# A routed 3x3 convolution on patches: one tap row read from DRAM and two copied inside SBUF, with the gate, routing and normalisation reordered

## The diff under test

The buffer XG now holds whole patches (100 pixels) on each partition. Only the first vertical tap is read from the DRAM windows, in two parts (lots 0 and 1, then lots 2 to 4), in 4 DMAs for each part; the other two taps are copied from it by DMA inside SBUF, shifted by one and two window rows. The ones come from DRAM by two DMAs at the start, not from GpSimd. ScalarE normalises in place of VectorE; the gate sums come from the normalised image by two smaller reductions, and no longer from the windows; logits of group g + 2 are computed during group g; routing precedes the finish of the group before. GpSimd spreads the probabilities (16 for each row, not 128), the finish multiplies in patch order and adds in four strips, the weight ring has 4 places in place of 5, index registers are loaded for each lot, the last lot of a group is turned one step later, and the table of pairs is laid by three engines.

```diff
+PART = (0, 2, 5)
+SPLITS = len(PART) - 1
+PATCH = WIN * WIN
+KEPT = GN * PATCH
+ACT_LAYS, DVE_LAYS = (0, 1, 2, 3), (4, 5, 6, 7)
...
-RING = 5
-
-C_OWN, C_CODE, C_SPAN, C_HOME, C_PAIR, C_END = 0, 256, 264, 520, 720, 780
-
-
-def build(nc, x, wgs, bg, wtab, consts, out):
+RING = 4
+SPREAD = KEEP * KEEP
...
+        def lay_even(e):
+            return (bass.AP(WP, e * E * PAIR, [[E * E * PAIR, KP], [PAIR, E], [1, NW]]),
+                    bass.AP(BLK, e * NW, [[H * W, KP], [0, E], [1, NW]]))
+
+        def lay_odd(e):
+            return (bass.AP(WP, e * PAIR + NW, [[E * E * PAIR, KP], [E * PAIR, E], [1, NW]]),
+                    bass.AP(BLK, e * NW, [[H * W, KP], [0, E], [1, NW]]))
...
             def write_windows(g):
-                u = g % 2
                 sp.wait_ge(windows_ready, g + 1)
                 if g > 1:
-                    sp.wait_ge(taps_loaded[u], 16 * TAPS * (g // 2))
-                sp.dma_start(windows_dram[u].rearrange("(p k) w -> p (k w)", k=NP), WIND[:]
+                    for part in range(SPLITS):
+                        sp.wait_ge(upper_loaded[part][g % 2], 16 * GI * (g // 2))
+                sp.dma_start(windows_dram[g % 2].rearrange("(p k) w -> p (k w)", k=NP), WIND[:]
                              ).then_inc(windows_written, 16)
 
-            def read_patches(g):
+            def read_part(g, part):
                 u = g % 2
+                first, last = PART[part] * LOT, PART[part + 1] * LOT
                 sp.wait_ge(windows_written, 16 * (g + 1))
                 if g > 1:
-                    sp.wait_ge(conv_done, LOTS * (g - 1))
-                for ky in range(TAPS):
-                    rows = bass.AP(XG[u], ky * GN * KROWS, [[ROWS * GN * KROWS, C], [KROWS, GN], [1, KROWS]])
-                    sp.dma_start(rows, windows_dram[u].rearrange("(n j) w -> j n w", j=C)
-                                 [:, :, ky * WIN:ky * WIN + KROWS]).then_inc(taps_loaded[u], 16)
+                    sp.wait_ge(conv_done, LOTS * (g - 2) + PART[part + 1])
+                for b in range(GI):
+                    rows = bass.AP(XG[u], (b * NP + first) * PATCH, [[ROWS * KEPT, C], [PATCH, last - first], [1, PATCH]])
+                    source = windows_dram[u].rearrange("(b n j) w -> b j n w", b=GI, j=C)[b]
+                    sp.dma_start(rows, source[:, first:last]).then_inc(upper_loaded[part][u], 16)
+
+            def shift_part(g, part):
+                u = g % 2
+                first, last = PART[part] * LOT, PART[part + 1] * LOT
+                size = (last - first) * PATCH - (TAPS - 1) * WIN
+                sp.wait_ge(upper_loaded[part][u], 16 * GI * (g // 2 + 1))
+                for ky in range(1, TAPS):
+                    rows = bass.AP(XG[u], ky * KEPT + first * PATCH, [[ROWS * KEPT, C], [NP * PATCH, GI], [1, size]])
+                    source = bass.AP(XG[u], first * PATCH + ky * WIN, [[ROWS * KEPT, C], [NP * PATCH, GI], [1, size]])
+                    sp.dma_start(rows, source).then_inc(lower_loaded[part][u], 16)
 
             def stores(g):
                 for q in range(2):
@@ -134,49 +163,75 @@
                     sp.dma_start(out_rows[g][:, q * HALF:(q + 1) * HALF],
                                  XT[g % XB][:, q * HALF:(q + 1) * HALF]).then_inc(out_stored, 16)
 
-            for g in range(XB):
-                load_x(g)
+            load_x(0)
+            load_x(1)
+            load_x(2)
+            load_x(3)
             write_windows(0)
-            sp.wait_ge(ones_set, 1)
-            read_patches(0)
+            read_part(0, 0)
+            shift_part(0, 0)
+            read_part(0, 1)
+            shift_part(0, 1)
             write_windows(1)
-            sp.wait_ge(ones_set, 2)
+            read_part(1, 0)
+            shift_part(1, 0)
             for g in range(GROUPS):
                 if g + 1 < GROUPS:
-                    read_patches(g + 1)
+                    read_part(g + 1, 1)
+                if g + 1 < GROUPS:
+                    shift_part(g + 1, 1)
+                if g + 2 < GROUPS:
+                    write_windows(g + 2)
                 if g > 0:
                     stores(g - 1)
+                if g + 2 < GROUPS:
+                    read_part(g + 2, 0)
                 if g > 0 and g + XB - 1 < GROUPS:
                     sp.wait_ge(out_stored, 32 * g)
                     load_x(g + XB - 1)
                 if g + 2 < GROUPS:
-                    write_windows(g + 2)
+                    shift_part(g + 2, 0)
...
+            def spread(g):
+                pool.wait_ge(own_ready, g + 1)
+                if g > 0:
+                    pool.wait_ge(spread_ready, g)
+                if g > 2:
+                    pool.wait_ge(out_ready, 2 * (g - 2))
+                span = [CONST[:, C_SPAN + SPREAD * i:C_SPAN + SPREAD * (i + 1)] for i in range(2)]
+                nc.gpsimd.tensor_scalar(PARTS[:, 0:SPREAD], span[0], PTWO[g % 2][:, 0:1], None, ALU.mult)
+                nc.gpsimd.tensor_scalar(PARTS[:, SPREAD:], span[1], PTWO[g % 2][:, 1:2], None, ALU.mult
+                                        ).then_inc(pool_chain, 1)
+                pool.wait_ge(pool_chain, g + 1)
+                nc.gpsimd.tensor_tensor(PBM[g % 3][:], PARTS[:, 0:SPREAD], PARTS[:, SPREAD:], ALU.add
+                                        ).then_inc(spread_ready, 1)
...
-            nc.gpsimd.memset(XG[0][:], 1.0).then_inc(ones_set, 1)
+            def spread(g):
+                pool.wait_ge(own_ready, g + 1)
+                if g > 0:
+                    pool.wait_ge(spread_ready, g)
+                if g > 2:
+                    pool.wait_ge(out_ready, 2 * (g - 2))
+                span = [CONST[:, C_SPAN + SPREAD * i:C_SPAN + SPREAD * (i + 1)] for i in range(2)]
+                nc.gpsimd.tensor_scalar(PARTS[:, 0:SPREAD], span[0], PTWO[g % 2][:, 0:1], None, ALU.mult)
+                nc.gpsimd.tensor_scalar(PARTS[:, SPREAD:], span[1], PTWO[g % 2][:, 1:2], None, ALU.mult
+                                        ).then_inc(pool_chain, 1)
+                pool.wait_ge(pool_chain, g + 1)
+                nc.gpsimd.tensor_tensor(PBM[g % 3][:], PARTS[:, 0:SPREAD], PARTS[:, SPREAD:], ALU.add
+                                        ).then_inc(spread_ready, 1)
+
             pool.wait_ge(table_loaded, 16)
-            nc.gpsimd.tensor_copy(bass.AP(WP, 0, [[E * E * PAIR, 128], [E * PAIR, E], [PAIR, E], [1, NW]]),
-                                  bass.AP(BLK, 0, [[H * W, 128], [NW, E], [0, E], [1, NW]])).then_inc(pairs_laid, 1)
-            nc.gpsimd.memset(XG[1][:], 1.0).then_inc(ones_set, 1)
-            pool.wait_ge(pairs_laid, 2)
+            for e in range(E):
+                last = nc.gpsimd.tensor_copy(*lay_even(e))
+            last.then_inc(pairs_laid, 1)
+            pool.wait_ge(pairs_laid, 3)
             for g in range(GROUPS):
                 pool.wait_ge(index_ready, g + 1)
-                index = pick_rows(pool, g, POOL_AT, LOTS * POOL_PAIRS)
                 for lot in range(LOTS):
-                    copies(g, lot, index)
+                    copies(g, lot)
+                    if lot == 1:
+                        spread(g)
...
             def gate(g):
-                dve.wait_ge(windows_ready, g + 1)
-                nc.vector.tensor_reduce(SUMS[:], WIND[:].rearrange("p (k w) -> p k w", k=NP),
-                                        AX.X, ALU.add).then_inc(sums_ready, 1)
+                dve.wait_ge(normalised, g + 1)
+                nc.vector.tensor_reduce(
+                    bass.AP(ROWSUM, 0, [[NB * PITCH, 128], [NB, H + 2], [1, KEEP]]),
+                    bass.AP(XN, 0, [[PITCH * PITCH, 128], [PITCH, H + 2], [PS, KEEP], [1, WIN]]), AX.X, ALU.add)
+                then_next(nc.vector.tensor_copy(bass.AP(ROWSUM, KEEP, [[NB * PITCH, 128], [NB, H + 2]]),
+                                                bass.AP(XN, W, [[PITCH * PITCH, 128], [PITCH, H + 2]])))
+                nc.vector.tensor_reduce(
+                    SUMS[:].rearrange("p (v h) -> p v h", v=NB),
+                    bass.AP(ROWSUM, 0, [[NB * PITCH, 128], [PS * NB, NB], [1, NB], [NB, WIN]]),
+                    AX.X, ALU.add).then_inc(sums_ready, 1)
...
             def finish(g):
                 dve.wait_ge(lot_turned, (g + 1) * LOTS)
                 blocks = bass.AP(YT, 0, [[2 * NP * C, 128], [NB, KEEP], [1, KEEP], [NP * C, 2], [NP, C]])
-                then_next(nc.vector.transpose(
-                    bass.AP(BLK, 0, [[H * W, 128], [PS * W, KEEP], [PS, KEEP], [W, PS], [1, PS]]), blocks))
+                then_next(nc.vector.transpose(BLK[:].rearrange("p (v h s q) -> p v h s q", v=KEEP, h=KEEP, s=2), blocks))
+                dve.wait_ge(spread_ready, g + 1)
+                patches = BLK[:].rearrange("p (k w) -> p k w", w=PIX)
+                prob = bass.AP(PBM[g % 3], 0, [[SPREAD, 128], [1, SPREAD], [0, PIX]])
+                then_next(nc.vector.scalar_tensor_tensor(patches, patches, 0.0, prob, ALU.max, ALU.mult))
                 for v in range(KEEP):
```

(184 more changed lines are left out.)

19 lines of the change are left out of this document (6 added, 13 removed).

## What the kernel has to compute

```python
v = _gn(x)                                   # per image and channel: (x - mean) / sqrt(var + 1e-5)
v = jnp.pad(v, ((0,0),(0,0),(0,8),(0,8)))    # 40 x 40
patched = patchify(v, 8)                     # 32*25 patches, each [32 channels, 10, 10], overlapping by 2
feat = patched.mean(axis=(2, 3))
logits = feat @ Wg + bg                      # 8 experts
probs = softmax(logits)
routing = one_hot(argmax(logits)) * probs    # one expert for each patch
# expert e: relu(conv3x3(patch, Wexp[e]) + bexp[e]); combined = the chosen expert's output times its probability
y = unpatchify(combined)[:, :, :32, :32]     # the inner 8 x 8 of each patch
return x + y
```

## The kernel as it stood

| | before |
|---|---|
| median of 3 runs | 220.8 us (218.99 to 221.44) |
| the profiled execution | 220.8 us, span 218.7 us |
| PE busy | 115.6 us (53%) |
| DVE busy | 141.7 us (65%) |
| ACT busy | 81.7 us (37%) |
| POOL busy | 80.0 us (37%) |
| sync queue's DMA packets | 81,792, 43.21 MB, 71.1% of 16 engines |
| mean granted TensorE clock | 0.82 of full speed |

### One profiled run, no edit

How to read it: one execution, slowest core, us unless ns; L and a number is a source line. 1 busy time by engine, 2 the same in 40 slices (tenths; PEclk the granted TensorE clock), 3 DMA queues, 4 the chain that set the end, 5 groups by cost and what they waited for, 6 DMA issues and landing times.

```text
span 218.7 us, 11088 instructions
## 1 busy us (share of the span) xinstructions
PE 115.6 (53%) x4880; PEld 106.3 (49%) x4880; DVE 141.7 (65%) x273; ACT 81.7 (37%) x242; POOL 80.0 (37%) x207
## 2 busy tenths in 40 slices
PE   0000309489375685577269636744664666963720
PEld 0000309378365574566258536743563656863620
DVE  2889793136997689581976577690976960467145
ACT  2391448009602930590019400780009500290000
POOL 9389339009302910580009300760009300291000
PEclk9999999957889959679955985699559675599985
DMA  6858997962399586996499469978299789802002
GB/s 226 330 245 206 274 316 181 234 158 114 132 251 255 168 326 168 238 263 225 151 287 253 149 279 222 239 208 304 79 285 280 291 206 226 234 7 90 15 3 96
DMA packets 82415, 44.91 MB, mean 205 GB/s; under 512 B 77888, under 2 KB 78016, under 8 KB 81344
## 3 DMA queue, kind: packets, MB, share of 16 engines
q1 hardware_dynamic: 81792, 43.21, 71.1%
q10 hardware_dynamic: 576, 1.00, 1.2%
HBM read 29.77 MB, written 14.43 MB: 202 GB/s over the span
## 4 chain that ended last, share of the span: by engine, by line
DMA 25%; SPq 23%; PE 20%; DVE 13%; issue 12%; ACT 3%; POOLq 2%; ACTq 1%; POOL 0%; DVEq 0%
PE conv_bank L395 18%; SPq L128 15%; DMA windows<-WIND 12%; DMA out<-XT 8%; SPq L134 7%; DMA XT<-x 5%; DVE NEWT L201 2%; ACT WIND L325 2%; DVE BLK L263 2%; PE pick_bank L383 2%; DVE XN L210 2%; POOLq L101 2%; DVE BLK L268 1%; DVE SUMS L216 1%; DVE STATS L194 1%
## 5 line engine op out<-in xcount | busy, mean ns | idle before, releaser
L395 PE MATMUL conv_bank<-XG,WS 128*32 128x64 f32 x4800 | 103.9, 256 | 61.8 <-issue 50.3
L395 PEld LDWEIGHTS conv_bank<-XG,WS 128*32 128x32 f32 x4800 | 94.8, 134 | 68.5 <-issue 62.2
L165 POOL COPY WS<-WP 128x192 f32 x200 | 61.0, 359 | 112.6 <-issue 97.2
L335 ACT COPY WS<-WP 128x192 f32 x200 | 52.2, 350 | 43.7 <-issue 39.1
L257 DVE STREAM_TRANSPOSE YT<-conv_bank 128x320 f32<-128x320 f32 x40 | 19.2, 500 | 17.9 <-PE conv_bank L395 17.9
L216 DVE TENSOR_REDUCE SUMS<-WIND 128x25 f32<-128x2500 f32 x8 | 22.0, 2753 | 6.2 <-ACT WIND L325 6.1
L194 DVE BATCH_NORM_STATS2 STATS<-XT 128x6 f32<-128x512 f32 x16 | 10.2, 681 | 17.3 <-DMA XT<-x 17.3
L325 ACT COPY WIND<-XN 128x2500 f32<-128x2500 f32 x8 | 18.8, 2352 | 1.7 <-DVE XN L210 1.7
L374 PE MATMUL logit_bank<-GATE,CONST 128*100 128x8 f32 x32 | 5.4, 278 | 22.8 <-DVE GATE L223 22.8
L263 DVE STREAM_TRANSPOSE BLK<-YT 128x1024 f32<-128x1024 f32 x8 | 17.1, 2140 | 0.1
L374 PEld LDWEIGHTS logit_bank<-GATE,CONST 128*100 128x100 f32 x32 | 4.7, 221 | 23.6 <-issue 22.0
(11 more groups left out here) (28 smaller groups left out, 55.1 us busy)
## 6 DMA issues: line engine op xcount, KB each, us to landing
XG<-windows SPq DMA_DIRECT2D x24, 1000.0 KB, 10.3
windows<-WIND SPq DMA_DIRECT2D x8, 1250.0 KB, 6.5
XT<-x SPq DMA_DIRECT2D x8, 512.0 KB, 5.1
out<-XT SPq DMA_DIRECT2D x16, 256.0 KB, 4.5
CONST<-consts ACTq DMA_DIRECT2D x1, 390.0 KB, 4.8
BLK<-wtab ACTq DMA_DIRECT2D x1, 384.0 KB, 9.6
WGS<-wgs ACTq DMA_DIRECT2D x1, 200.0 KB, 6.4
BG<-bg ACTq DMA_DIRECT2D x1, 4.0 KB, 8.2
```

The source lines that it names most:

```text
L165: last = nc.gpsimd.tensor_copy(WS[:, at % RING, ACT_PAIRS + i, :], WP[:, bass.ds(index[lot * POOL_PAIRS + i], PAIR)])
L335: last = nc.scalar.copy(WS[:, at % RING, i, :], WP[:, bass.ds(index[lot * ACT_PAIRS + i], PAIR)])
L395: last = nc.tensor.matmul(o, WS[:, at % RING, n % LOT * 2 + b // 2, column:column + C], taps, start=kx == 0, stop=kx == TAPS - 1)
```

## On the chip

The kernel now needs 12.8% more time.

The changed kernel takes 247.84 us (median of 12 runs, 244.62 to 249.5) against 220.06 us (12 runs, 216.77 to 222.55): a ratio of 1.128, 95% interval 1.122 to 1.135. It is slower by 28 us. The profiled execution took 249.42 us, with a span of 247.6 us.

A forecast was written before the change was run, and what follows sets the result against it. The prediction took the one sync queue's 24 us turn as the bound: 220.8 us, less 16 for some six turns shortened to 21.4 us, less 3 at the start, gives 202 us, range 188 to 219.

The forecast's parts named there:

- the old turn: Sync queue of the kernel before: a loop every 24 us ends last; VectorE works 16.8 us of it, off this path.
- little DMA work to save: DMA engines' work in one turn: 17.6 us after the change, only 2.2 us less than before.
- the copies' rate: Two taps copied in SBUF: 2.5 MB in long runs, estimated at the write's rate, 6.9 us a turn.
- The recorded way to the slow side: SBUF copies at 1.25 MB in 6.65 us: 13.3 us, turn 27.8, kernel about 240 us; slower given 0.14.
- 3.8 us exposed: Sync queue's turn: waits for two reads and a write, about 2.2 us each, partly filled by store and load.
- 21.4 us a turn: Sync queue's new turn: 17.6 us of DMA work plus 3.8 exposed, 2.6 us less, 16 us over some six turns.
- The sum: Whole kernel: 220.8 us less 16 for some six shorter turns and 3 for the start gives 202 us.
- the fixed part of a landing: Each wait on the sync queue: 7.0 us from load issue to landing, less 4.8 of work, about 2.2 us.
- the start, taken as a gain of 3 us: Start: fills leave GpSimd, sums skip the window copy, table shared out, against 2.6 MB of ones; 3 us gained.

## Review

### Why the prediction was wrong

Measured: 247.8 us, slower by 28 us; predicted: 202 us, faster. The main cause is the order of the waits on the one sync queue. Each group's two reads must land before their copies can be issued, and these waits, with the issuing between them, stand in one line with the next group's write, the stores and the load of x. With the three taps read from DRAM again as before, and all else of the change kept, the kernel took 224.0 us. With every byte, copy and arithmetic step of the change kept and only the order altered, it took 218.8 us, level with before: 231.8 us with the second copies moved behind the next write, 226.0 with the selection on TensorE also put back after the third lot, 218.8 with the queue's order at the start changed in the same way as well.

- **Right: the old turn, and that there was little DMA work to save.** The prediction said that the kernel before ran in turns of 24 us set by the sync queue, with VectorE off the path. With the three taps read from DRAM as before and VectorE busy 24 us less, the kernel was no faster than before. The DMA work was to fall by about 2 us a turn, to 17.6; it fell by 0.9, from 19.7 us (0.83 of 23.75 us, the mean of two turns) to 18.8 (0.73 of 25.8).
- **Right: the copies' rate.** It was estimated at 362 GB/s, the write's; copies, write and stores together moved at 360 GB/s. The recorded way to the slow side (copies that run no faster than the write's start-to-landing rate, 240 us) named a time near the measured one, but by another mechanism: with three quarters of the copied bytes left out the kernel still took 230.7 us. Their bytes matter because the write queues behind them: a turn was 3.5 us shorter without them.
- **Wrong, the step that failed: "3.8 us exposed" and so "21.4 us a turn".** Exposed is the time of a turn in which the DMA engines have no work; it was 7.0 us (25.8 less 18.8), and the turns took 25.1 us on average. The sum had the landings but not the issuing: twelve reads and copies at 0.6 us or more stand between the landings, 8.8 us in the turn that starts at 107.88 us (2.58 + 1.25 + 3.74 + 1.26), and while the queue issues small reads or waits for them the engines have little to do (shares of 0.38 and 0.09 in two such stretches). With the second copies moved behind the next write, so that one of these waits is covered, one turn measured 22.3 us with 3.6 exposed, near the forecast, and the kernel fell from 247.8 to 231.8 us. The prediction had put the fixed part of a landing at 2.2 us. For it the Trainium skill, "DMA: Bandwidth & Descriptors", section "Anatomy of one DMA", gives about 2 us, fitted on another kind of queue. Here 125 KB reads, 0.35 us of transfer at 362 GB/s, take 3.0 us to land, so the trace agrees roughly.
- **Wrong: the start, taken as a gain of 3 us.** The write of group 2's windows began 7.9 us later. The rest of the change did gain there: with the three taps read from DRAM as before, this write began 3.6 us earlier than before the change. What held it was the queue: group 1's write stood at 35.6 us (27.5 before), behind the read of group 0's second part, although its windows were laid by 28.6 us. With it moved ahead, on top of the other two edits, the kernel went from 226.0 to 218.8 us.
- **Missing: the order on TensorE, in the tail.** The load of x now waits behind the write; VectorE takes the statistics of that x before the routing; and TensorE stands at the next group's selection after the first lot of a group, 35.3 us in all (9.8 before). It then has two lots more to do when the last data come. With the selection back after the third lot alone, the kernel took 240.8 us.
- **Missing: TensorE close behind the queue.** The sum let every microsecond off the queue's turn come off the kernel. With the three changes of order the turn fell to 21.7 us and the last write went out 11 us earlier than before the change, yet the kernel was only level with before. In the kernel before, over two turns of 47.5 us, TensorE worked 28.8 us and stood for 13.2 in pauses for which no view of the profile names a cause, 21 us a turn. So it had less than 3 us a turn to give (an estimate from these numbers), about what the forecast took out of the turn; and in the kernel with the three changes of order it needed 23.0 us a group.

The Trainium skill, "Perfetto Trace Analysis", section "What 'DMA-bound' means", names three things on one of which a DMA-bound kernel is bound: the DMA engines, an issuing sequencer that is solid with slices, and SBUF reads. Neither of the first two was full here (engines 0.73; about 13 of 26 us of issuing in the turn that starts at 107.88 us): what set the turn was the series of landings and issues, which such shares don't show.

What stays open: the 2% that are left with the three taps read from DRAM and the rest of the change in place, which were not taken apart, and what ends TensorE's pauses.

### What to carry to other kernels

Where a transfer needs an earlier one to have landed, put work of another group between the read and the dependent copy on the same queue; a wait placed directly behind its own read delays everything behind it, and here one exchange of two entries was worth 16 us of 248. Price a queue's turn as landings plus issues in series, next to the engines' work, and price the start and the tail by themselves. A load that stands late in such a queue also reaches the engines that take their work in order, so look at what they do before they get to the work that others wait for. And before a turn is priced shorter, price the engine that comes next with its pauses: TensorE looked idle for 9 of 24 us here and had less than 3 to give.

### What the runs showed of the hardware

Copies from SBUF to SBUF on 32 partitions, in runs of 3.9 to 5.9 KB, moved together with a write and stores at 360 GB/s, no slower than the write and load of before (362 GB/s, 1.75 MB in 4.8 us of work). In the changed kernel each read of 10 or 15 windows by 32 partitions, and each copy, took 0.6 us or more to issue on the sync queue; the load of x and the write, with no queue in front of them, took 0.33 to 0.35 us in the kernel before and with the second copies moved behind the write.

At the end of every kernel of this study TensorE ran the convolutions in runs of about 2.0 us (127 or 128 matmuls, each with a weight load) with pauses of 1.3 to 2.0 us; earlier in the changed kernel the pauses reached 4.4 us. The views of the profile name no cause for them, but the packets in the trace point to one. The pauses stand 256 TensorE instructions apart, or a multiple of that. A kernel's 9760 matmuls and weight loads are a little over 38 times 256, and 38 is the number of packets on a queue of instructions (from the page of the kernel with the three changes of order: packets, MB, share of 16 engines):

```profile
q8 instruction: 38, 0.62, 1.1%
```

In the last group of that kernel each pause ended 2.2 to 2.8 us after such a packet of 16 KB had started. So TensorE seems to wait there for its next instructions. No run changed the number or the place of these packets, so this rests on the coincidence alone and is not shown by an experiment.
